# A graph network kernel on one Trainium2 core: in its first stage, x normalized by VectorE and ScalarE alone, and the degree work regrouped

## The chip, the cores and the metric

One core of a Trainium2 chip runs the whole kernel. The metric is the device time of one execution in microseconds (us), taken as the median of several runs. One further execution was recorded by the hardware profiler; the page and the trace quoted here come from it.

The engines are named PE (TensorE), DVE (VectorE), ACT (ScalarE), POOL (GpSimd) and SP (SyncE). Each runs its own instructions in order, and semaphores join them.

## What is computed

Two residual layers over a graph of 6250 nodes with 128 features and 206,250 edges, sorted by destination (the second layer's edge features are summed per destination and pass through a three-layer perceptron). Only the first half of the first layer meets the change:

```python
h = relu(layernorm(x))                    # x: 6250 x 128
H = h @ W.T + b
H = (H - mean(H, 0)) * rsqrt(var(H, 0) + 1e-5) * gamma + beta
deg_hat = 1.0 + segment_sum(ones, dst, 6250)
dinv = rsqrt(deg_hat)
out = segment_sum(H[src] * (dinv[src] * dinv[dst])[:, None], dst, 6250) + H * (dinv * dinv)[:, None]
x = x + relu(out)
```

## The kernel before

The kernel is a row of blocks; each ends only when every engine has reached its end. The first block (lines 392 to 761) does three things at once. The second (lines 926 on) prepares tables and edge lists, then a long loop does the edge sums, and a last block does the perceptron.

**The chunks of x.** x lies in on-chip memory as 49 columns of 128 nodes, in 13 chunks of four columns (chunk 12 has one). After the row statistics (to L129), each chunk is normalized into one of four ring slots (`h_ring`), four instructions of 128x128 a chunk. Before, chunks 2, 6 and 10 are normalized by POOL (L489), chunks 3, 5, 7 and 9 by ACT (L660) and chunks 0, 1, 4, 8, 11 and 12 by DVE (L563). PE transposes the chunk (`turn_h`, L738), ACT takes relu into `ht_ring` (L673), PE multiplies with the weights (`apply_linear`, L750), ACT saves the product (L677), and DVE takes its batch statistics (`bn_part`, L588). A ring slot is free again when PE has transposed the chunk four before.

**The degrees.** For nine batches of edges DVE makes a 0/1 matrix (`make_hot`, L274), in four buffers taken in turn, and PE counts it with nine matmuls of one column (`count`, L309). A buffer can be filled again only after the counts of the batch four before:

```python
def make_hot(v, b):
    if b >= HOTS:
        v.wait_ge(counted, DB * (b - HOTS + 1))
```

Then, for three thirds r, DVE makes `low_hot` (`make_low`, L286) and `block_hot` (`make_blocks`, L291) and multiplies the latter by the counts (`weigh_blocks`, L296), and PE places each third with 27 matmuls (`place_degrees`, L316). The sum goes into `dinv` (L625), DVE's last instruction of the block.

**The order** is written out by hand. PE's loop over c takes `turn_h(c)`, then `apply_linear(c - 1)`, then the counts that `COUNT_AT` lists for c; all 81 placing matmuls come after the loop:

```python
COUNT_AT = {1: (0, 1), 2: (2,), 3: (3,), 5: (4,), 6: (5,), 7: (6,), 8: (7,), 9: (8,)}
for c in range(CHUNKS + 1):
    if c < CHUNKS: turn_h(c)
    if 1 <= c: apply_linear(c - 1)
    for b in COUNT_AT.get(c, ()): count(pe, b, ps_y)
place_degrees(pe, ps_x)
```

ACT's loop normalizes chunk c + 2 (if it is ACT's) ahead of the relu of chunk c and the save of chunk c - 1. DVE's order is the list of calls at L568 to L625: hots stand one at a time between normalized chunks, `weigh_degrees` stands near the end, and the last six `bn_part` follow it. POOL clears the half of `acc` that held x (L495) when all chunks are normalized.

Of the kernel before, what the change touches and what calls it, by code (L numbers as in the profile page):

```python
# [11 lines left out]
ALU = mybir.AluOpType  # L12
# [3 lines left out]
P = 128  # L16
# [6 lines left out]
CP = CT * WT  # L23
WC = 96
R = 3
# [8 lines left out]
def gnn_kernel(nc, x, src, dst, edge_attr, w_gcn, b_gcn, gamma, beta, u, w1, b1, w2, b2, w3, b3, out):  # L34
# [26 lines left out]
    def width(c):  # L61
        return min(BC, NB - c * BC)
# [9 lines left out]
    with ExitStack() as ctx:  # L72
# [211 lines left out]
        def make_low(v, r):  # L284
            whole = [CP, P, S]
            return v.tensor_tensor(low_hot[r][:], node_low[:, r * S:(r + 1) * S].unsqueeze(1).to_broadcast(whole),  # L286
                                   iota_node[:], ALU.is_equal)
# [21 lines left out]
                pe.matmul(ps_tally[0:CP, k:k + 1], hot[b % HOTS][:, c].rearrange("p n t -> p (n t)"), ones_col[:],  # L309
                          start=True, stop=True).then_inc(counted, 1)  # L310

        def place_degrees(pe, ps_degree):
            for r in range(R):
                pe.wait_ge(low_made, r + 1)
                for c in range(S):
                    pe.matmul(ps_degree[:, 0:NB], low_hot[r][:, :, c], block_hot[:, r, :, c],  # L316
                              start=(r == 0 and c == 0), stop=(r == R - 1 and c == S - 1)).then_inc(placed_deg, 1)

        with ExitStack() as scope:
# [39 lines left out]

            (eps_ok, counting, dst_in, w_in, zeroed, ident_ok, consts, pen_ok, tiles_ok,  # L360
             groups_ok, turned, turn_read, lims, chosen, by_ok, rows_t, chunks_ok, slots_t, dve_step, pool_step, var_ok,
             root_ok, norm_ok, w_turned, wg_ready, h_by_dve, h_by_pool, h_by_act, h_turned, ht_ready, lin_ready, lin_saved, bn_ok,
             minus_ok) = (sem(n, scope) for n in
                "eps_ok counting dst_in w_in zeroed ident_ok consts pen_ok tiles_ok "
                "groups_ok turned turn_read lims chosen by_ok rows_t chunks_ok slots_t dve_step pool_step var_ok "
                "root_ok norm_ok w_turned wg_ready h_by_dve h_by_pool h_by_act h_turned ht_ready lin_ready lin_saved bn_ok "
                "minus_ok".split())
            W_LOADS = 7
            CONSTS = 7

            BY_POOL, BY_ACT = (2, 6, 10), (3, 5, 7, 9)
            BY_DVE = tuple(c for c in range(CHUNKS) if c not in BY_POOL + BY_ACT)

            def h_is_ready(pe, c):
                for made, ready in ((BY_DVE, h_by_dve), (BY_POOL, h_by_pool), (BY_ACT, h_by_act)):
                    if c in made:
                        pe.wait_ge(ready, made.index(c) + 1)

            def h_slot_is_free(engine, c):
                if c >= HELD_H:  # L380
                    engine.wait_ge(h_turned, c - HELD_H + 1)

            COUNT_AT = {1: (0, 1), 2: (2,), 3: (3,), 5: (4,), 6: (5,), 7: (6,), 8: (7,), 9: (8,)}
            assert BATCHES == 9
            ROW_LOADS = 6
            EVEN = GB // 16 * 16
# [5 lines left out]
            with nc.Block() as block:  # L392
# [30 lines left out]
                def _(pool):  # L423
# [57 lines left out]
                                   allow_small_or_imprecise_dtypes=True))  # L481
                    link(pool.memset(degs[:], 0.0))
                    link(pool.memset(over[:], 0.0))
                    pool.wait_ge(norm_ok, 1)
                    for c in BY_POOL:
                        h_slot_is_free(pool, c)
                        for k in range(width(c)):
                            n = c * BC + k
                            ins = pool.tensor_scalar(h_ring[:, c % HELD_H, k, :], xs[:, n, :], rstd[:, n:n + 1],  # L489
                                                     shift[:, n:n + 1], ALU.mult, ALU.add)  # L490
                        ins.then_inc(h_by_pool, 1)
                    pool.wait_ge(h_by_pool, len(BY_POOL))
# [6 lines left out]
                def _(v):  # L499
# [57 lines left out]
                    def normalize(c):  # L557
                        if c not in BY_DVE:
                            return
                        h_slot_is_free(v, c)  # L560
                        for k in range(width(c)):
                            n = c * BC + k
                            ins = v.tensor_scalar(h_ring[:, c % HELD_H, k, :], xs[:, n, :], rstd[:, n:n + 1],  # L563
                                                  shift[:, n:n + 1], ALU.mult, ALU.add)
                        ins.then_inc(h_by_dve, 1)

# [8 lines left out]
                    low_nodes(v, link)  # L575
                    make_hot(v, 2)
                    make_hot(v, 3)
                    normalize(2)
                    normalize(3)
                    v.tensor_copy(chunk_start[:], chunk_row[:, 0, :].rearrange("a (r s) -> a s r", r=R))  # L580
                    link(v.tensor_tensor(chunk_row[:, 1, :], chunk_row[:, 1, :], chunk_row[:, 0, :], ALU.subtract))
                    link(v.tensor_reduce(span_row[:, 1:2], chunk_row[:, 1, :], AX.X, ALU.max))
                    link(v.tensor_scalar(span_row[:, 0:2], span_row[:, 0:2], 0.0, None, ALU.max))
                    v.tensor_copy(span_int[:], span_row[:, 0:2])

                    def bn_part(c):
                        v.wait_ge(lin_saved, c + 1)
                        return v.bn_stats(bstats[:, c, :], h_t[:, c * NC:min(N, (c + 1) * NC)])  # L588

                    normalize(4)  # L590
                    make_hot(v, 4)
                    normalize(5)
                    make_hot(v, 5)
                    make_low(v, 0)
                    normalize(6)
                    make_hot(v, 6)
                    bn_part(0)
                    make_low(v, 1)
                    normalize(7)
                    make_hot(v, 7)  # L600
                    bn_part(1)
                    make_low(v, 2)
                    normalize(8)
                    make_hot(v, 8)
                    bn_part(2)
                    make_blocks(v, 0)
                    normalize(9)
                    bn_part(3)
                    make_blocks(v, 1)
                    normalize(10)  # L610
                    bn_part(4)
                    for c in range(11, CHUNKS):
                        normalize(c)
                        bn_part(c - 6)
                    v.wait_ge(w_in, 16 * W_LOADS)
                    find_scale(v, link)
                    link(make_blocks(v, 2))
                    weigh_degrees(v, link, ps_y)
                    for c in range(CHUNKS - 6, CHUNKS):
                        ins = bn_part(c)  # L620
                    link(ins)
                    v.bn_aggr(bn[:, 0:2], bstats[:].rearrange("p c k -> p (c k)")).then_inc(bn_ok, 1)
# [5 lines left out]
                def _(act):  # L628
# [27 lines left out]
                    def normalize(c):  # L656
                        h_slot_is_free(act, c)
                        for k in range(width(c)):
                            n = c * BC + k
                            ins = act.activation(h_ring[:, c % HELD_H, k, :], xs[:, n, :], ACT.Identity,  # L660
                                                 scale=rstd[:, n:n + 1], bias=shift[:, n:n + 1])
# [22 lines left out]
                def _(pe):  # L684
# [46 lines left out]
                    def turn_h(c):  # L731
                        h_is_ready(pe, c)
                        if c >= 2:
                            pe.wait_ge(ht_ready, c - 1)
                        else:
                            pe.wait_ge(turn_read, 2 * R)
                        for k in range(width(c)):
                            ins = pe.transpose(ps_turn[c % 2][:, k * P:(k + 1) * P], h_ring[:, c % HELD_H, k, :], ident[:])  # L738
                        ins.then_inc(h_turned, 1)

                    def apply_linear(c):
# [12 lines left out]
                    for c in range(CHUNKS + 1):  # L754
# [1152 lines left out]
```

## Time and profile before

| | us |
|---|---|
| median of 3 runs | 744.25 |
| the three runs | 744.25, 744.35, 734.72 |
| the profiled execution | 733.88 |
| its span, first to last instruction | 731.9 |
| PE busy in the span | 672.4 (92%) |
| DVE busy | 565.3 (77%) |
| ACT busy | 456.6 (62%) |
| POOL busy | 148.8 (20%) |

The first block takes the first 61.4 us of the span, the second block and the start of the loop the time to about 128, the loop runs to about 666, and the last block fills the rest. The profiled execution lies 1.98 us above its own span. A duration in a row is the time from start to end of an instruction or a merged group; an engine takes the next instruction a little before the end of the one ahead, so the time that an instruction holds its engine is better read from start to start.

### The profile page before, as it was taken

What the parts mean: (1) busy time and instruction counts of PE and PEld (TensorE: products, weight loads), DVE (VectorE), ACT (ScalarE), POOL (GpSimd) and SP (SyncE); (2) the same over time, 40 slices, a digit from 0 to 9 for tenths busy, and PEclk for the clock granted to TensorE, in tenths of its full rate; (3) what the DMA queues carried; (4) which work ended last, traced back from release to release, by engine and by line L of the source; (5) the groups of instructions that cost most, each with busy time, mean ns of one, the idle gap of its engine ahead of it and who ended that gap; (6) DMA issues with size and microseconds to landing.
All of it is one profiled execution on the core that took longest, in us unless ns stands there. A gap on an engine that the chain in (4) does not pass through costs nothing. (4 is left out here: it accounts for less than half of the span.)

```text
span 731.9 us, 21543 instructions
## 1 busy us (share of the span) xinstructions
PE 672.4 (92%) x9010; PEld 576.5 (79%) x9010; DVE 565.3 (77%) x1114; ACT 456.6 (62%) x811; POOL 148.8 (20%) x184
## 2 busy tenths in 40 slices
PE   3996665899999999999999999989999999998997
PEld 2766554688898888888888988979889888896554
DVE  7997945988888888888898888488888898845632
ACT  4382562676666666666766666376666766666862
POOL 8363811111111110011111111020000000003622
PEclk9996665999999999999999999999999999999999
DMA  9004300656555544445555555365455555660122
GB/s 260 11 1 170 118 13 2 221 213 217 217 218 216 194 178 174 178 174 183 209 215 215 215 215 202 136 220 211 175 179 185 210 215 215 215 172 5 33 68 76
DMA packets 64972, 119.75 MB, mean 164 GB/s; under 512 B 3170, under 2 KB 22832, under 8 KB 64900
## 3 DMA queue, kind: packets, MB, share of 16 engines
q1 hardware_dynamic: 63332, 117.82, 45.9%
q0 software_dynamic: 576, 1.12, 0.6%
q8 instruction: 34, 0.56, 0.3%
q10 hardware_dynamic: 1008, 0.07, 0.1%
q14 instruction: 22, 0.18, 0.1%
HBM read 115.81 MB, written 4.03 MB: 164 GB/s over the span
## 5 line engine op out<-in xcount | busy, mean ns | idle before, releaser
L1568 PE MATMUL ps_product<-counts_sb,table_sb 128*128 128x240 f16 (+1 forms) x2646 | 408.7, 261 | 0.0
L1387 ACT CAST counts_sb<-ps_counts 128x588 f16<-128x588 f32 x524 | 335.9, 649 | 103.3 <-PE ps_counts L1558 59.9
L1558 PE MATMUL ps_counts<-key_hot,lo_hot 128*128 128x147 bf16 x2096 | 385.0, 232 | 14.8 <-DVE key_hot L1436 6.2
L1568 PEld LDWEIGHTS ps_product<-counts_sb,table_sb 128*128 128x128 f16 x2646 | 240.4, 97 | 8.1
L1558 PEld LDWEIGHTS ps_counts<-key_hot,lo_hot 128*128 128x128 bf16 x2096 | 198.2, 98 | 59.8 <-ACT counts_sb L1387 17.5
L1436 DVE TENSOR_TENSOR key_hot<-key,iota_key 128x1176 bf16<-128x1176 f16 x262 | 200.4, 765 | 0.0
L1431 DVE TENSOR_TENSOR lo_hot<-src_lo,iota_key 128x1024 bf16<-128x1024 f16 x262 | 181.0, 691 | 17.1 <-PE ps_counts L1558 12.6
L1371 POOL TENSOR_SCALAR place_hot<-iota_c,slot_now 128x96 f32<-128x96 f32 x81 | 60.9, 765 | 472.0 <-PE ps_place L1604 456.0
L1447 DVE TENSOR_TENSOR attr_hot<-rel,iota_w 128x640 f32<-128x640 int16 x81 | 66.9, 826 | 55.3 <-PE ps_sums L1578 55.3
L1578 PE MATMUL ps_sums<-attr,attr_hot 128*32 128x128 f32 x3240 | 95.3, 276 | 0.0
L1578 PEld LDWEIGHTS ps_sums<-attr,attr_hot 128*32 128x32 f32 x3240 | 87.9, 111 | 4.5 <-issue 4.1
L1396 ACT COPY sums_sb<-ps_sums 128x384 f32<-128x384 f32 x27 | 12.9, 478 | 88.1 <-PE ps_sums L1578 88.1
L1477 DVE TENSOR_TENSOR acc<-acc,ps_place 128x96 f32 x81 | 20.5, 254 | 20.6 <-PE ps_place L1604 12.2
L1767 DVE TENSOR_TENSOR y_ring<-ps_three,x_ring 128x512 f32<-128x512 f32 (+1 forms) x13 | 8.6, 660 | 29.4 <-PE ps_three L1877 24.1
L933 POOL DMA_INDIRECT src_raw<-src_padded,begin_int x17 | 21.3, 1252 | 5.4 <-issue 4.9
L1604 PE MATMUL ps_place<-place_hot,sums_sb 128*128 128x96 f32 x162 | 22.0, 272 | 0.0
L1745 POOL TENSOR_TENSOR x_ring<-attr,b_rows 128x512 f32<-128x512 f32 (+1 forms) x13 | 15.6, 1204 | 25.7 <-DVE y_ring L1767 25.7
L867 ACT ACTIVATE attr<-attr,nodes_below 128x128 f32<-128x128 f32 x49 | 20.2, 497 | 0.8 <-DVE nodes_below L858 0.8
L1604 PEld LDWEIGHTS ps_place<-place_hot,sums_sb 128*128 128x128 f32 x162 | 20.2, 191 | 0.0
L1032 ACT ACTIVATE table_sb<-ps_rows,dinv 128x128 f16<-128x128 f32 x49 | 13.9, 380 | 9.5 <-PE ps_rows L955 7.8
L1138 DVE SCALAR_TENSOR_TENSOR table_sb<-ps_rows,dinv,table_sb 128x128 f16<-128x128 f32 x49 | 13.8, 340 | 7.7 <-ACT table_sb L1032 7.7
L1814 ACT ACTIVATE z_ring<-ps_one,cols 128x512 f32<-128x512 f32 (+1 forms) x13 | 8.7, 672 | 16.0 <-PE ps_one L1866 16.0
(280 smaller groups left out, 541.6 us busy)
## 6 DMA issues: line engine op xcount, KB each, us to landing
attr<-in_edge_attr_dram SPq DMA_DIRECT2D x80, 1280.0 KB, 10.5
acc<-in_x_dram SPq DMA_DIRECT2D x4, 768.0 KB, 9.7
attr<-in_x_dram SPq DMA_DIRECT2D x12, 256.0 KB, 5.2
out_dram<-y_ring SPq DMA_DIRECT2D x12, 256.0 KB, 2.3
src_padded<-in_src_dram SPq DMA_DIRECT2D x1, 805.5 KB
attr<-in_edge_attr_dram SPq DMA_DIRECT2D x2, 320.0 KB, 7.9
attr<-in_edge_attr_dram SPq DMA_DIRECT2D x1, 640.0 KB, 3.9
raw_d<-in_dst_dram SPq DMA_DIRECT2D x1, 480.0 KB
```

What stands on the lines that cost most here:

```text
L867: ins = act.activation(h2_ring[:, c % 2, k * P:(k + 1) * P], x_again[:, n, :], ACT.Relu, scale=rstd[:, n:n + 1], bias=shift[:, n:n + 1])
L933: pool.indirect_dma_start(src_raw[:, k, :], None, src_elements, bass.IndirectOffsetOnAxis(ap=begin_int[:, k:k + 1], axis=0))\
L1371: pool.tensor_scalar(place_hot[:, n % R, :], iota_c[:], slot_now[:, kind, s:s + 1], None, ALU.is_equal).then_inc(place_hots, 1)
L1387: act.copy(counts_sb[s % 2][:].rearrange("p h (n t) -> p h n t", n=WN) [:, :, :, k * QUAD:(k + 1) * QUAD], ps_counts[n % 2][:, :, 0:KEYS]. ...
L1431: v.tensor_tensor(lo_hot[:, n % HELD], src_lo[:, tiles].rearrange("p (b c) -> p b c", c=2).unsqueeze(2) .to_broadcast(whole), iota_lo[:].u ...
L1436: v.tensor_tensor(key_hot[:, n % HELD], key[:, tiles].rearrange("p (b c) -> p b c", c=2).unsqueeze(2) .to_broadcast(whole), iota_key[:].un ...
L1447: v.tensor_tensor(attr_hot[:, r], rel[:, r, :, s * CG:(s + 1) * CG].unsqueeze(3) .to_broadcast(whole), iota_w[:].unsqueeze(1).unsqueeze(1) ...
L1477: v.tensor_tensor(win, win, ps_place[:, kind * WC:(kind + 1) * WC], ALU.add)\
L1558: ins = pe.matmul(ps_counts[quad % 2][:, c, 0:KEYS], lo_hot[:, held, pair, :, q % 2], key_hot[:, held, pair, :, q % 2], start=True, stop=True)
L1568: ins = pe.matmul(ps_product[side][:, 0:SLOTS] if tiles == TS else product, table_sb[:, h, low, :], counts_sb[side][:, h, :] if tiles == T ...
L1578: ins = pe.matmul(ps_sums[g * W:(g + 1) * W, j * P:(j + 1) * P], attr_hot[:, j, t, g, :], attr[:, j * CG + g, t * P:(t + 1) * P], start=(t ...
L1604: pe.matmul(ps_place[:, j * WC:(j + 1) * WC], sums_sb[:, j, :], place_hot[:, j, :], start=True, stop=True).then_inc(placed, 1)
```

## The change

POOL's three chunks go to the other two engines: ACT has five chunks (2, 3, 5, 8, 11) and normalizes its first two at once, DVE has eight (0, 1, 4, 6, 7, 9, 10, 12). DVE makes hots 4 to 8 in a row behind chunk 4, and PE counts them two batches at a time, at other places of its loop. `make_low`, `make_blocks` and `weigh_blocks` are done third by third between chunks, each `make_blocks` followed by a wait for its own end. The matmuls of a third are issued by PE inside its loop, behind chunks 9, 11 and 12. The small work on `chunk_start` and `span_int` moves behind the last normalized chunk. `h_of(c, k)` is the old slice of `h_ring` under a name. The diff, without the edits of semaphore names and of that slice:

```diff
-        def place_degrees(pe, ps_degree):
-            for r in range(R):
+        def place_degrees(pe, ps_degree, kinds):
+            for r in kinds:
                 pe.wait_ge(low_made, r + 1)
...
-            BY_POOL, BY_ACT = (2, 6, 10), (3, 5, 7, 9)
-            BY_DVE = tuple(c for c in range(CHUNKS) if c not in BY_POOL + BY_ACT)
+            BY_ACT = (2, 3, 5, 8, 11)
+            BY_DVE = tuple(c for c in range(CHUNKS) if c not in BY_ACT)
...
-            COUNT_AT = {1: (0, 1), 2: (2,), 3: (3,), 5: (4,), 6: (5,), 7: (6,), 8: (7,), 9: (8,)}
+            COUNT_AT = {1: (0, 1), 2: (2, 3), 4: (4, 5), 5: (6, 7), 6: (8,)}
+            DEGREES_AT = {9: 0, 11: 1, 12: 2}
...
-                    pool.wait_ge(norm_ok, 1)
-                    for c in BY_POOL:
-                        h_slot_is_free(pool, c)
-                        for k in range(width(c)):
-                            n = c * BC + k
-                            ins = pool.tensor_scalar(h_ring[:, c % HELD_H, k, :], xs[:, n, :], rstd[:, n:n + 1],
-                                                     shift[:, n:n + 1], ALU.mult, ALU.add)
-                        ins.then_inc(h_by_pool, 1)
-                    pool.wait_ge(h_by_pool, len(BY_POOL))
...
                     make_hot(v, 2)
                     make_hot(v, 3)
-                    normalize(2)
-                    normalize(3)
+
+                    def bn_part(c):
+                        v.wait_ge(lin_saved, c + 1)
+                        return v.bn_stats(bstats[:, c, :], h_t[:, c * NC:min(N, (c + 1) * NC)])
+
+                    normalize(4)
+                    for b in range(4, BATCHES):
+                        make_hot(v, b)
+                    make_low(v, 0)
+                    link(make_blocks(v, 0))
+                    normalize(6)
+                    bn_part(0)
+                    bn_part(1)
+                    normalize(7)
+                    make_low(v, 1)
+                    bn_part(2)
+                    v.wait_ge(counted, CC)
+                    link(v.tensor_copy(tally[:], ps_y[0:CP, 0:CC]))
+                    weigh_blocks(v, 0)
+                    normalize(9)
+                    normalize(10)
+                    link(make_blocks(v, 1))
+                    weigh_blocks(v, 1)
+                    bn_part(3)
+                    bn_part(4)
+                    make_low(v, 2)
+                    link(make_blocks(v, 2))
+                    weigh_blocks(v, 2)
+                    normalize(12)
+                    for c in range(5, 8):
+                        bn_part(c)
                     v.tensor_copy(chunk_start[:], chunk_row[:, 0, :].rearrange("a (r s) -> a s r", r=R))
...
-                    normalize(4)
-                    make_hot(v, 4)
-                    normalize(5)
-                    make_hot(v, 5)
-                    make_low(v, 0)
-                    normalize(6)
-                    make_hot(v, 6)
-                    bn_part(0)
-                    make_low(v, 1)
-                    normalize(7)
-                    make_hot(v, 7)
-                    bn_part(1)
-                    make_low(v, 2)
-                    normalize(8)
-                    make_hot(v, 8)
-                    bn_part(2)
-                    make_blocks(v, 0)
-                    normalize(9)
-                    bn_part(3)
-                    make_blocks(v, 1)
-                    normalize(10)
-                    bn_part(4)
-                    for c in range(11, CHUNKS):
-                        normalize(c)
-                        bn_part(c - 6)
                     v.wait_ge(w_in, 16 * W_LOADS)
                     find_scale(v, link)
-                    link(make_blocks(v, 2))
-                    weigh_degrees(v, link, ps_y)
-                    for c in range(CHUNKS - 6, CHUNKS):
+                    for c in range(8, CHUNKS):
                         ins = bn_part(c)
...
                     normalize(BY_ACT[0])
+                    normalize(BY_ACT[1])
                     for c in range(CHUNKS + 1):
-                        if c + 2 in BY_ACT[1:]:
+                        if c + 2 in BY_ACT[2:]:
                             normalize(c + 2)
...
                         for b in COUNT_AT.get(c, ()):
                             count(pe, b, ps_y)
-                    place_degrees(pe, ps_x)
+                        if c in DEGREES_AT:
+                            place_degrees(pe, ps_x, (DEGREES_AT[c],))
```

## Rows read from the trace of the kernel before

**Rows 1.** Engines by stretch: span, busy us, granted clock; first row names the columns.

```profile
core 0: us, PE busy (x) PEld busy (x) DVE busy (x) ACT busy (x) POOL busy (x), PEclk, DMA share, GB/s
23.20:58.70 35.50, 34.74 (x229) 25.08 (x229) 34.91 (x83) 21.26 (x43) 17.16 (x13) 1.00 0.00 1
58.70:61.40 2.70, 2.45 (x27) 2.24 (x25) 0.61 (x5) 0.29 (x1) 0.00 (x0) 0.65 0.00 0
61.40:128.00 66.60, 39.47 (x374) 31.94 (x378) 45.80 (x137) 31.78 (x84) 27.19 (x25) 0.60 0.25 83
```

**Rows 2.** Timeline of DVE: start, us, line, operation, tiles, count, idle before.

```profile
30.95 0.24 DVE L580 COPY chunk_start<-chunk_row 1x81 f32<-1x81 f32 x1
...
31.90 1.09 DVE L563 TENSOR_SCALAR h_ring<-acc,rstd,shift 128x128 f32<-128x128 f32 x4
32.92 1.33 DVE L274 TENSOR_TENSOR deg_hot<-drel,iota_deg 128x1080 bf16<-128x1080 int16 x2
34.18 2.01 DVE L286 TENSOR_TENSOR low_hot<-node_low,iota_node 120x3456 f16<-120x3456 f16 x1
36.14 0.75 DVE L274 TENSOR_TENSOR deg_hot<-drel,iota_deg 128x1080 bf16<-128x1080 int16 x1
36.81 0.68 DVE L588 BATCH_NORM_STATS2 bstats<-acc 128x6 f32<-128x512 f32 x1
37.41 2.00 DVE L286 TENSOR_TENSOR low_hot<-node_low,iota_node 120x3456 f16<-120x3456 f16 x1
...
42.50 1.23 DVE L563 TENSOR_SCALAR h_ring<-acc,rstd,shift 128x128 f32<-128x128 f32 x4
...
51.44 0.87 DVE L291 TENSOR_TENSOR block_hot<-node_block,iota_node 120x1323 f16<-120x1323 f16 x1
52.35 0.25 DVE L301 CAST tally<-ps_y 120x81 f16<-120x81 f32 x1
52.63 2.44 DVE L296 TENSOR_TENSOR block_hot<-block_hot,tally 120x1323 f16<-120x1323 f16 x3
...
58.25 0.51 DVE L622 BATCH_NORM_AGGREGATE bn<-bstats 128x2 f32<-128x78 f32 x1
...
61.19 0.21 DVE L625 TENSOR_TENSOR dinv<-dinv,ps_x 128x49 f32<-128x49 f32 x1 [2.05 <-PE ps_x L316]
```

**Rows 3.** Timeline of PE, same columns.

```profile
31.02 1.91 PE L309 MATMUL ps_y<-ones_col,deg_hot 128*120 128x1 bf16 x18
32.80 1.09 PE L738 MATMUL turn<-ident,h_ring 128*128 128x128 f32 x4
33.69 1.91 PE L750 MATMUL turn<-ht_ring,wg_t 128*128 128x512 f32 x2
35.39 0.71 PE L309 MATMUL ps_y<-ones_col,deg_hot 128*120 128x1 bf16 x9
35.96 0.63 PE L738 MATMUL turn<-ident,h_ring 128*128 128x128 f32 x4
36.43 1.02 PE L750 MATMUL turn<-ht_ring,wg_t 128*128 128x512 f32 x2
37.29 0.61 PE L309 MATMUL ps_y<-ones_col,deg_hot 128*120 128x1 bf16 x9
...
53.57 7.59 PE L316 MATMUL ps_x<-block_hot,low_hot 120*128 120x49 f16 x81
```

**Rows 4.** Timeline of ACT, same columns.

```profile
36.22 1.64 ACT L660 ACTIVATE h_ring<-acc,shift,rstd 128x128 f32<-128x128 f32 x4
37.76 0.58 ACT L673 ACTIVATE ht_ring<-turn 128x512 f32<-128x512 f32 x1
```

**Rows 5.** Timeline of POOL, same columns.

```profile
25.44 1.96 POOL L489 TENSOR_SCALAR h_ring<-acc,rstd,shift 128x128 f32<-128x128 f32 x4 [4.15 <-DVE shift L129]
34.00 6.71 POOL L489 TENSOR_SCALAR h_ring<-acc,rstd,shift 128x128 f32<-128x128 f32 x4 [6.60 <-PE turn L738]
...
49.68 5.40 POOL L495 MEMSET acc<- 128x6346 f32 x1 [4.73 <-DVE h_ring L563]
```

More of the change, by code:

```diff
@@ L361, in gnn_kernel @@
              groups_ok, turned, turn_read, lims, chosen, by_ok, rows_t, chunks_ok, slots_t, dve_step, pool_step, var_ok,
-             root_ok, norm_ok, w_turned, wg_ready, h_by_dve, h_by_pool, h_by_act, h_turned, ht_ready, lin_ready, lin_saved, bn_ok,
+             root_ok, norm_ok, w_turned, wg_ready, h_by_dve, h_by_act, h_turned, ht_ready, lin_ready, lin_saved, bn_ok,
              minus_ok) = (sem(n, scope) for n in
@@ L365, in gnn_kernel @@
                 "groups_ok turned turn_read lims chosen by_ok rows_t chunks_ok slots_t dve_step pool_step var_ok "
-                "root_ok norm_ok w_turned wg_ready h_by_dve h_by_pool h_by_act h_turned ht_ready lin_ready lin_saved bn_ok "
+                "root_ok norm_ok w_turned wg_ready h_by_dve h_by_act h_turned ht_ready lin_ready lin_saved bn_ok "
                 "minus_ok".split())
@@ L369, in gnn_kernel @@
             CONSTS = 7
-            BY_POOL, BY_ACT = (2, 6, 10), (3, 5, 7, 9)
-            BY_DVE = tuple(c for c in range(CHUNKS) if c not in BY_POOL + BY_ACT)
+            BY_ACT = (2, 3, 5, 8, 11)
+            BY_DVE = tuple(c for c in range(CHUNKS) if c not in BY_ACT)
             def h_is_ready(pe, c):
-                for made, ready in ((BY_DVE, h_by_dve), (BY_POOL, h_by_pool), (BY_ACT, h_by_act)):
+                for made, ready in ((BY_DVE, h_by_dve), (BY_ACT, h_by_act)):
                     if c in made:
@@ L381, in h_slot_is_free, with h_of @@
                     engine.wait_ge(h_turned, c - HELD_H + 1)
-            COUNT_AT = {1: (0, 1), 2: (2,), 3: (3,), 5: (4,), 6: (5,), 7: (6,), 8: (7,), 9: (8,)}
+            def h_of(c, k):
+                return h_ring[:, c % HELD_H, k, :]
+            COUNT_AT = {1: (0, 1), 2: (2, 3), 4: (4, 5), 5: (6, 7), 6: (8,)}
+            DEGREES_AT = {9: 0, 11: 1, 12: 2}
             assert BATCHES == 9
@@ L562, in normalize @@
                             n = c * BC + k
-                            ins = v.tensor_scalar(h_ring[:, c % HELD_H, k, :], xs[:, n, :], rstd[:, n:n + 1],
+                            ins = v.tensor_scalar(h_of(c, k), xs[:, n, :], rstd[:, n:n + 1],
                                                   shift[:, n:n + 1], ALU.mult, ALU.add)
@@ L584, in _ @@
                     v.tensor_copy(span_int[:], span_row[:, 0:2])
-                    def bn_part(c):
-                        v.wait_ge(lin_saved, c + 1)
-                        return v.bn_stats(bstats[:, c, :], h_t[:, c * NC:min(N, (c + 1) * NC)])
-                    normalize(4)
-                    make_hot(v, 4)
-                    normalize(5)
-                    make_hot(v, 5)
-                    make_low(v, 0)
-                    normalize(6)
-                    make_hot(v, 6)
-                    bn_part(0)
-                    make_low(v, 1)
-                    normalize(7)
-                    make_hot(v, 7)
-                    bn_part(1)
-                    make_low(v, 2)
-                    normalize(8)
-                    make_hot(v, 8)
-                    bn_part(2)
-                    make_blocks(v, 0)
-                    normalize(9)
-                    bn_part(3)
-                    make_blocks(v, 1)
-                    normalize(10)
-                    bn_part(4)
-                    for c in range(11, CHUNKS):
-                        normalize(c)
-                        bn_part(c - 6)
                     v.wait_ge(w_in, 16 * W_LOADS)
                     find_scale(v, link)
-                    link(make_blocks(v, 2))
-                    weigh_degrees(v, link, ps_y)
-                    for c in range(CHUNKS - 6, CHUNKS):
+                    for c in range(8, CHUNKS):
                         ins = bn_part(c)
@@ L659, in normalize @@
                             n = c * BC + k
-                            ins = act.activation(h_ring[:, c % HELD_H, k, :], xs[:, n, :], ACT.Identity,
+                            ins = act.activation(h_of(c, k), xs[:, n, :], ACT.Identity,
                                                  scale=rstd[:, n:n + 1], bias=shift[:, n:n + 1])
@@ L737, in turn_h @@
                         for k in range(width(c)):
-                            ins = pe.transpose(ps_turn[c % 2][:, k * P:(k + 1) * P], h_ring[:, c % HELD_H, k, :], ident[:])
+                            ins = pe.transpose(ps_turn[c % 2][:, k * P:(k + 1) * P], h_of(c, k), ident[:])
                         ins.then_inc(h_turned, 1)
```

## The prediction

> **What bounds the kernel now.** The table of stretches comes first, because a share of the whole span says nothing about one block. It shows that the change touches a block of 61.4 us in which DVE is the full engine: 34.91 of 35.50 us busy between 23.2 and 58.7, against 34.74 for PE and 21.26 for ACT [rows 1]. PE's busy share is a modelled one, and DVE's is not, so I read the order of DVE next. Its timeline has no idle entry worth a word from 23 us until its last instruction, which sat idle 2.05 us until PE's placing matmuls ended; so DVE's own list was through at 61.19 - 2.05 = 59.14 us, and the block ended with PE [rows 2]. PE's timeline shows why: its loop was over at 53.57, and 81 placing matmuls took 7.59 us, 0.094 each [rows 3]. So the block has two ends close together: DVE's list (59.14) and PE's (61.16). A time is gained only if both move, and any wait put into DVE's list is paid in full.
>
> **The change, part by part.** All times are of the profiled execution, 733.88 us (span 731.9), and prices are start to start.
>
> 1. *Chunks 2, 6, 10 leave POOL; DVE has two whole chunks more.* One costs 32.92 - 31.90 = 1.02 us [rows 2]; DVE pays 2.04. ACT pays one more, 1.64 by its row [rows 4], and it has room: 21.26 busy of 35.50 [rows 1]. POOL's own rows leave; what it did there was off the end, as DVE did not wait for it. *Relief:* DVE's chunk that ran beside POOL took 1.23 against 1.09 alone, so 0.1 comes back [rows 2]. POOL suffered more, 6.71 against 1.96 [rows 5], but on no path. I take 0.1; bounds 0 and, if every such instruction beside POOL lost as much, about 1.
>
> The Trainium skill (SBUF — State Buffer, Who interferes with whom) says that VectorE and GpSimd share a port pair as an exclusive lock, and that the one that comes first blocks the other wholly. By that alone POOL's 11.8 us of normalizing could each block DVE, and the relief would be the larger term; the rows show the blocking nearly all on POOL's side.
>
> 2. *Placing by thirds.* The tail goes: DVE's 2.05 us of waiting, if PE is done by the new end. Working below.
>
> 3. *Hots 4 to 8 at once.* This is where I see new waits. Hot b needs the counts of batch b - 4, and those stand in PE's loop behind chunks. The first counts (0 and 1) are in the same place as before, 31.02 to 32.93, and batch 2 ends at 35.39 + 0.71 = 36.10, since what precedes it on PE is unchanged [rows 3]. DVE reaches the place earlier than before: hots 2 and 3 end at 30.95, the work on `chunk_start` that filled 30.95 to 31.90 has moved away, and chunk 4 ends at 31.97 [rows 2]. A hot costs (34.18 - 32.92) / 2 = 0.63. Hot 4 waits 0.1 (half of the first counts), hot 5 waits 0.2 (32.93), and ends at 33.6. Hot 6 waits for batch 2: 36.10 - 33.6 = **2.5**. Hot 7 finds batch 3 counted, which now follows batch 2 on PE, and ends at 37.4. Hot 8 needs batch 4, at c = 4. PE after batch 3: 35.96 + 0.6 = 36.5, then transposes 3 (0.47) and product 2 (0.86), by 35.96, 36.43 and 37.29 [rows 3], at 37.8; transposes 4 at 38.3; product 3 needs ACT's relu of chunk 3, which stands behind ACT's chunk 5 (36.22 to 37.86) and takes 0.58 [rows 4], so it runs 38.4 to 39.3; counts 0.61: 39.9. Hot 8 waits 39.9 - 37.4 = **2.5**. Sum of the waits 5.3. Behind the waiting hot stands all of DVE's list, and PE waits for it: chunk 6 is DVE's.
>
> 4. *Two more waits of `make_blocks` for its own end.* Each costs an overlap of 0.08 and a gap of about 0.04 (0.87 busy, 0.91 to the next) [rows 2]; with two of them 0.2.
>
> 5. *The moved work* (`chunk_start`, thirds, `bn_part`) is the same instructions in another order: no change in DVE's sum.
>
> DVE's new list ends at 59.14 + 2.04 + 5.3 + 0.2 - 0.1 = 66.6, and `dinv` starts there if PE is done. Is it? Chunk 9 is normalized at 40.5 (hot 8's end) + 1.96 (low) + 0.91 (block) + 1.02 + 1.2 (two statistics of 0.60) + 1.02 + 1.96 + 0.6 + 0.28 (tally) + 0.8 (weigh) + 1.02 = 51.3 [rows 2]. From there PE needs, at the speed of 36 us [rows 3]: chunk 9 with a third (0.47 + 0.86 + 27 x 0.094 = 3.9), chunk 10 (1.3), chunk 11 with a third (3.9), chunk 12's transpose, product 11 and the last third (0.1 + 0.86 + 2.5 = 3.5), product 12 (0.3): 64.3, and ACT saves it by about 64.6. DVE asks for it at 66.6 - 0.89 (aggregate to the end of its list) - 0.26 = 65.4 [rows 2]. So the placing is hidden, with 0.8 us to spare. Without that cover it costs what the third rival below says.
>
> *POOL's clearing* waits for chunk 12, which now comes late. Behind it DVE has eight statistics (7 x 0.60 + 0.26), `chunk_start` (0.95) and 0.89, at least 6.3 us; the clearing takes 5.40 [rows 5]. Hidden; if not, its excess would be the new end of the block.
>
> **Sum:** 66.6 against 61.19, **5.4 us slower**: 739.3 in the terms of the profiled execution. Nothing behind the block is edited, so the rest moves along. The runs shown lie at 734.7 and 744.3, and the profiled execution belongs to the lower; their median is 744.25, and I carry the sum there: **749.6 us** (+0.7%).
>
> **Rivals.**
>
> *PE is at speed one chunk earlier.* The same pair of product matmuls held PE 1.70 us at 33.69 and 0.86 at 36.43, and transposes 0.89 and then 0.47 [rows 3], though the granted clock stands at 1.00 (2.4 GHz) over the whole stretch [rows 1]. The change of speed falls just where hot 6 waits. Were PE at its faster rate from 29 us, batch 2 would come some 3 us sooner; hot 6 would not wait and hot 8 at most 2.1: +2.2 us, 746.4. For it: runs of a kernel need not change speed at the same moment. Against: PE's work up to 35 us is unchanged.
>
> *PE falls to half from about 51 us.* PE was almost never without work between 23 and 58.7, and now waits twice for DVE, for chunk 6 (from about 42.8, that is 39.9 with counts 5 to 7, transposes 5 and product 4, to 44.4) and for chunk 9 (about 49.4 to 51.3). At the slower rates PE's end is 51.3 + (0.89 + 1.70 + 2.5) + 2.6 + 5.1 + (0.25 + 1.70 + 2.5) + 0.35 = 68.9; with ACT's save 0.3, the last statistic 0.26 and 0.89, the list ends at 70.3: +9.1, 753.3. The granted clock did fall (mean 0.65 in 58.7 to 61.4, so partly 1.2 GHz) [rows 1], but with PE busy 2.45 of those 2.70 us.
>
> The Trainium skill (TensorE: Matmul & The Clock Gate, HAM oscillation — how this bites in real kernels) says that idle gaps of the engine bring the clock down. By that rule this rival holds; the trace before agrees only in part, as there the clock fell behind a stretch of steady small matmuls.
>
> *PE slow all through the block* from 35.39: nine chunks of 2.6, the counts at 0.95 a batch, placing 7.6; its end would be 35.4 + 1.9 + 23.3 + 2.3 + 4.8 + 7.6 = 75.3 and the list 76.8: +15.6, 759.8, just over 2%.
>
> *The other side: the second block gains.* The mean granted clock is 0.60 from 61.4 to 128, where PE is busy 39.47 of 66.6 us and DVE only 45.80 [rows 1]. If spreading the placing matmuls keeps the clock up, PE's work there shrinks by up to 39.47 x 0.40 = 15.8. From a third of it on the path (5.4) the change is not slower; half of it gives -2.5, 741.8. Against: DVE is busy for two thirds of that time, and none of that block's instructions is edited.
>
> *The change doesn't do what it says:* hots in a row mean nothing if DVE is held by counts anyway. That is the forecast itself; the 2.05 us that placing gives back is then cancelled by the 2.04 of the added chunks.
>
> **How the numbers follow.** The forecast (749.6, between 748 and 751.5 by its own small terms) has 0.50; PE early 0.12; half from 51 us 0.18; half throughout 0.05; the second block's gain 0.10; something else 0.05. The range is 737 to 757 us: the runs before lie 9.6 us apart, and the same sum at the lower level gives 739.3 (742.9 for the second rival). It leaves out the slow end, half of the second block's gain and the unnamed rest. Over and under 2% (14.9 us, about what a measurement of this kernel can tell from no change): faster 0.03, from the far end of the second block's gain; slower 0.06, from PE slow throughout; within 2% 0.91.
>
> **What would show it.** DVE idle some 2.5 us ahead of hot 6 and again ahead of hot 8, released by the counts; DVE's `dinv` without a wait for placing; the block's end near 67; two waits of PE for normalized chunks. The forecast is wrong if the hots run without a gap, if PE's third placing or product 12 still comes last, or if the second block changes length by more than 2 us.

## The result and the profile after

The changed kernel takes **742.69 us**, the median of 42 runs (740.99 to 747.28). The kernel before, in 42 runs beside them, takes 738.36 (734.21 to 745.92): ratio **1.0059, 95% interval 1.0041 to 1.0077**, or 4.3 us slower. The profiled executions lie further apart: 740.6 (span 738.5) against 733.88 (span 731.9), 6.6 to 6.7 us. A ratio compares runs made side by side and leaves out those more than 1.5% above a kernel's fastest, so it need not be the quotient of two medians.

Where in the span those 6.6 us lie can be read from three marks: the start of `dinv`, which ends the first block, the loop's first `attr_hot`, and the end.

| profiled execution | first block ends | second block | rest |
|---|---|---|---|
| before | 61.19 | 57.03 | 613.68 |
| after | 68.01 | 57.24 | 613.25 |

All of it is in the first block, +6.8. Its engines by stretch, which answers to [rows 1] (span, then busy us of each engine, granted clock, DMA share, GB/s):

```profile
core 0: us, PE busy (x) PEld busy (x) DVE busy (x) ACT busy (x) POOL busy (x), PEclk, DMA share, GB/s
23.50:59.20 35.70, 31.34 (x222) 23.05 (x222) 32.03 (x70) 22.41 (x45) 1.54 (x1) 1.00 0.00 1
59.20:65.00 5.80, 3.33 (x31) 2.82 (x29) 5.49 (x16) 1.11 (x3) 3.86 (x1) 1.00 0.00 0
65.00:68.20 3.20, 0.00 (x0) 0.00 (x0) 3.12 (x10) 0.29 (x1) 0.00 (x0) 0.62 0.00 0
68.20:128.00 59.80, 33.17 (x300) 27.82 (x301) 39.34 (x127) 28.91 (x80) 27.17 (x25) 0.64 0.29 93
```

PE has nothing left to do after 62.5, while DVE is busy to the end: DVE's list alone now sets the end. DVE was idle for 35.70 - 32.03 = 3.7 us of the first stretch, where before it was idle for 0.6. Its timeline, which answers to [rows 2] (start, us, line, operation, tiles, count, idle before):

```profile
32.29 1.35 DVE L274 TENSOR_TENSOR deg_hot<-drel,iota_deg 128x1080 bf16<-128x1080 int16 x2
34.43 1.35 DVE L274 TENSOR_TENSOR deg_hot<-drel,iota_deg 128x1080 bf16<-128x1080 int16 x2 [0.80 <-PE ps_y L309]
38.35 0.72 DVE L274 TENSOR_TENSOR deg_hot<-drel,iota_deg 128x1080 bf16<-128x1080 int16 x1 [2.56 <-PE ps_y L309]
38.99 2.02 DVE L286 TENSOR_TENSOR low_hot<-node_low,iota_node 120x3456 f16<-120x3456 f16 x1
...
59.25 0.23 DVE L604 COPY chunk_start<-chunk_row 1x81 f32<-1x81 f32 x1
59.41 0.22 DVE L605 TENSOR_TENSOR chunk_row<-chunk_row 1x81 f32<-1x81 f32 x1
59.67 0.22 DVE L606 TENSOR_REDUCE span_row<-chunk_row 1x1 f32<-1x81 f32 x1
59.92 3.15 DVE L607 TENSOR_SCALAR span_row<-span_row 1x2 f32<-1x2 f32 x1
63.11 0.16 DVE L608 CAST span_int<-span_row 1x2 int32<-1x2 f32 x1
...
68.01 0.19 DVE L618 TENSOR_TENSOR dinv<-dinv,ps_x 128x49 f32<-128x49 f32 x1
```

Two things are to be seen. The hots wait twice, 0.80 + 2.56 = 3.36 us, released by the counts. And L607, an operation on two numbers, takes 3.15 us. In the kernel before the same instruction, with no clearing beside it, took 0.16:

```profile
31.63 0.16 DVE L583 TENSOR_SCALAR span_row<-span_row 1x2 f32<-1x2 f32 x1
```

L607 ends as POOL's clearing ends, 57.66 + 5.40 = 63.06 (POOL's timeline, answering to the last of [rows 5]):

```profile
57.66 5.40 POOL L490 MEMSET acc<- 128x6346 f32 x1 [36.07 <-DVE h_ring L558]
```

PE's timeline, answering to [rows 3]:

```profile
29.53 2.01 PE L744 MATMUL turn<-ht_ring,wg_t 128*128 128x512 f32 x2
31.34 1.26 PE L309 MATMUL ps_y<-ones_col,deg_hot 128*120 128x1 bf16 x18
32.46 0.63 PE L732 MATMUL turn<-ident,h_ring 128*128 128x128 f32 x4
32.93 1.02 PE L744 MATMUL turn<-ht_ring,wg_t 128*128 128x512 f32 x2
...
42.99 0.66 PE L732 MATMUL turn<-ident,h_ring 128*128 128x128 f32 x4 [1.89 <-DVE h_ring L558]
...
49.82 0.66 PE L732 MATMUL turn<-ident,h_ring 128*128 128x128 f32 x4 [1.80 <-DVE h_ring L558]
...
59.66 2.62 PE L316 MATMUL ps_x<-block_hot,low_hot 120*128 120x49 f16 x27
62.10 0.43 PE L744 MATMUL turn<-ht_ring,wg_t 128*128 128x128 f32 x2
```

A pair of products takes 2.01 at 29.53 and 1.02 from 32.93 on: PE came to its faster rate at about 31.7 here, and at 35.4 or a little later before [rows 3]. It waits for chunks 6 and 9, and is done at 62.5, 5.5 us ahead of `dinv`.

The path, from DVE's list end before (59.14): + 0.3 (the list began later, the sums of normalizing at 22.53 against 22.23) + 2.04 (two chunks) + 3.36 (hots) + 2.99 (L607, 3.15 - 0.16) + 0.2 (links) = 68.0; measured 68.01. The 2.05 us of waiting for placing [rows 2] is gone, as the change wanted.

### The profile page after: what moved, and what is told of

Read it like the earlier page. It is cut to its first block and busy times, and to the rows that moved or that the text cites. A ratio compares the mean times of both kernels' runs of the same rounds, so it can differ in the third digit from the quotient of the medians.

```text
span 738.5 us, 21542 instructions
## 1 busy us (share of the span) xinstructions
PE 669.0 (91%) x9010; PEld 574.7 (78%) x9010; DVE 570.4 (77%) x1122; ACT 458.9 (62%) x815; POOL 136.9 (19%) x172
```

## The experiments

### Is it the clearing that holds L607?

One kernel keeps the clearing and writes the two numbers one at a time:

```diff
-link(v.tensor_scalar(span_row[:, 0:2], span_row[:, 0:2], 0.0, None, ALU.max))
-v.tensor_copy(span_int[:], span_row[:, 0:2])
+v.tensor_scalar(span_row[:, 0:1], span_row[:, 0:1], 0.0, None, ALU.max)
+link(v.tensor_scalar(span_row[:, 1:2], span_row[:, 1:2], 0.0, None, ALU.max))
+for k in range(2):
+    v.tensor_copy(span_int[:, k:k + 1], span_row[:, k:k + 1])
```

> The maximum over span_row and the copy to span_int, each one DVE instruction on two elements, are each written as two instructions on one element; all else as changed. Theory (POOL's clear of acc holds a port that DVE's two-element instruction needs, so that DVE stood from 59.92 to 63.07 until the clear ended at 63.06): none of the one-element instructions is held, each takes about 0.15 us, DVE's last instruction of the block moves from 68.0 to about 65.2 and the span of 738.5 falls by about 2.8, to 735.7. Rival (the instruction waits for something else, such as the reduction ahead of it or the slow end of an earlier write): one of the one-element instructions is held until the clear has ended all the same, and block and span stay within 0.5 us.

DVE's and POOL's timelines of that kernel:

```profile
59.80 0.14 DVE L607 TENSOR_SCALAR span_row<-span_row 1x1 f32<-1x1 f32 x1
59.87 0.13 DVE L608 TENSOR_SCALAR span_row<-span_row 1x1 f32<-1x1 f32 x1
60.04 0.20 DVE L610 CAST span_int<-span_row 1x1 int32<-1x1 f32 x2
...
65.00 0.19 DVE L620 TENSOR_TENSOR dinv<-dinv,ps_x 128x49 f32<-128x49 f32 x1
```

```profile
57.53 5.40 POOL L490 MEMSET acc<- 128x6346 f32 x1 [35.98 <-DVE h_ring L558]
```

The clearing is as long as ever and runs beside all of this; the instructions are not held, and the block ends 3.0 us earlier (65.00). Median 740.69 of 10 runs, 2.0 below that of after; ratio to before 1.0016 (0.9972 to 1.0061).

The second leaves out the clearing of all but the last 74 columns, so that x stays in the others and is added into the sums, and leaves L607 as it was:

```diff
-pool.memset(acc[:, 1, :], 0.0)
+pool.memset(acc[:, 1, NB * P:], 0.0)
```

> POOL clears only the last 74 of the 6346 columns of acc's second half, so x stays in the others and is added into the sums. DVE's list is the changed kernel's, with its two-element instruction. Theory (port held by the clear): the instruction at L607 takes 0.16 us where it took 3.15, DVE's last instruction of the block comes at about 65.0 and the span falls by about 3.0. Rival (something else holds it): it takes about 3.1 us again and nothing moves.

```profile
64.16 0.16 DVE L607 TENSOR_SCALAR span_row<-span_row 1x2 f32<-1x2 f32 x1
```

L607 is back at 0.16. Its block still ended at 69.25, for another reason: in this execution, the slowest of its ten, PE came to speed only at 40.4 us, and the hots waited 0.46 + 0.18 + 2.75 + 0.18 + 3.91 = 7.5. Median 740.91; ratio 1.0012 (0.9966 to 1.0057).

The converse puts the five `chunk_start` and span instructions of the kernel before behind its last normalized chunk, beside the clearing, and moves nothing else:

```diff
-v.tensor_copy(chunk_start[:], chunk_row[:, 0, :].rearrange("a (r s) -> a s r", r=R))
...
 for c in range(11, CHUNKS):
     normalize(c)
     bn_part(c - 6)
+v.tensor_copy(chunk_start[:], chunk_row[:, 0, :].rearrange("a (r s) -> a s r", r=R))
...
```

> The kernel before, with one edit: the five instructions on chunk_start and span_int stand behind the last normalized chunk, as in the changed kernel. POOL's clear ran from 49.68 to 55.08 there. Theory (the clear holds the two-element instruction): L583 starts at about 50.7 and is held until the clear ends, about 4.3 us; the weighing and the placing move back by as much, and the block ends about 4 us later, the span at about 736. Rival (the long instruction of the changed kernel belongs to its other edits): L583 takes 0.16 us, and the block ends where it did, near 61.4.

DVE's timeline of it, then POOL's:

```profile
49.49 0.23 DVE L610 COPY chunk_start<-chunk_row 1x81 f32<-1x81 f32 x1
...
50.17 4.32 DVE L613 TENSOR_SCALAR span_row<-span_row 1x2 f32<-1x2 f32 x1
54.52 0.16 DVE L614 CAST span_int<-span_row 1x2 int32<-1x2 f32 x1
...
65.65 0.21 DVE L625 TENSOR_TENSOR dinv<-dinv,ps_x 128x49 f32<-128x49 f32 x1 [2.02 <-PE ps_x L316]
```

```profile
49.08 5.39 POOL L495 MEMSET acc<- 128x6346 f32 x1 [4.73 <-DVE h_ring L563]
```

49.08 + 5.39 = 54.47, where L613 ends (54.49): held 4.2 us. The block ends 4.5 us later than before (65.65), and DVE's list without its last wait as much (63.63 against 59.14). The median (739.47; ratio 1.0, 0.9955 to 1.0045) doesn't show that, because the runs before spread over 10 us themselves; the lowest of its ten runs, 739.09, lies 5.0 above the lowest of the runs before beside them, 734.13. So it is the clearing and the two elements together; either one taken away frees DVE. What else ran beside the clearing was not held: an element alone, a copy of 81, the statistics of `acc`.

### Are the hot waits a matter of four buffers, and of PE's speed?

Nine buffers, so that no hot waits for one:

```diff
-HOTS = 4
+HOTS = 9
```

> Nine buffers for the hots in place of four, so that no hot waits for a count; all else as changed, with the clear and the two-element instruction. Theory (the hots' waits, 0.80 and 2.56 us in the changed kernel's trace, stand in DVE's full list and are paid in full): no idle time of DVE ahead of the hots, the list ends 3.4 us earlier, at about 64.6, the block too; the clear starts earlier by as much, so L607 is held by about 3 us again. Rival (DVE only meets PE's pace at the next place): the waits come back ahead of the statistics or of a free slot of h_ring, and less than 1 us is gained.

```profile
32.30 3.24 DVE L274 TENSOR_TENSOR deg_hot<-drel,iota_deg 128x1080 bf16<-128x1080 int16 x5
46.76 0.25 DVE L590 CAST tally<-ps_y 120x81 f16<-120x81 f32 x1 [2.62 <-PE ps_y L309]
59.11 3.14 DVE L607 TENSOR_SCALAR span_row<-span_row 1x2 f32<-1x2 f32 x1
67.18 0.19 DVE L618 TENSOR_TENSOR dinv<-dinv,ps_x 128x49 f32<-128x49 f32 x1
```

The five hots run in one piece, as said. But in this execution PE came to speed only at 40.1, and DVE waited 2.62 for the same counts further on, at the tally, so that the block ended only 0.8 earlier: here it went as the rival had it. The execution took 741.05, one of the two slowest of ten; the median, 737.61, is 5.1 below that of after (ratio to before 0.9984, 0.9937 to 1.0031). In most runs, then, the kernel gains more than this trace shows; none of them was profiled, so where those 5.1 us lie is not shown.

How long the hots wait goes with the moment at which PE comes to its faster rate, over five executions with four buffers. The moment is read from the pair of products (1.91 or 1.02) and from the 18 counts (1.91 or 1.10; after's 1.26 at 31.34 has the change within it):

| execution | PE's faster rate from about | hots wait |
|---|---|---|
| after | 31.7 | 0.80 + 2.56 = 3.4 |
| after, once more | 31.3 | 0.55 + 2.57 = 3.1 |
| single elements | 31.5 | 0.74 + 2.57 = 3.3 |
| two chunks to POOL | 36.3 | 0.18 + 2.46 + 2.48 = 5.1 |
| small clearing | 40.4 | 7.5 |

### What the two chunks cost DVE

Chunks 6 and 9 go to POOL, with its loop of the kernel before (left out of the cut):

```diff
-BY_ACT = (2, 3, 5, 8, 11)
+BY_POOL, BY_ACT = (6, 9), (2, 3, 5, 8, 11)
```

> The changed kernel with chunks 6 and 9 given back to POOL; nothing else. Theory (each chunk on DVE is 1.02 us of a list that sets the end): DVE's work between hot 8 and its last instruction falls by 2.0 us, and PE gets chunks 6 and 9 before DVE would have made them, so the block ends about 2 us earlier than with the changed kernel at the same moment of PE's change of speed. Rival (POOL and DVE hold each other up at the shared port): the DVE instructions beside POOL's grow by 1 us or more in sum, POOL's chunk 6 takes over 4 us and PE's wait for it stays, and less than 1 us comes back.

POOL's timeline, then DVE's:

```profile
34.69 1.75 POOL L493 TENSOR_SCALAR h_ring<-acc,rstd,shift 128x128 f32<-128x128 f32 x4 [12.81 <-PE turn L741]
41.63 3.91 POOL L493 TENSOR_SCALAR h_ring<-acc,rstd,shift 128x128 f32<-128x128 f32 x4 [5.20 <-PE turn L741]
```

```profile
40.57 0.72 DVE L274 TENSOR_TENSOR deg_hot<-drel,iota_deg 128x1080 bf16<-128x1080 int16 x1 [2.48 <-PE ps_y L309]
41.21 2.02 DVE L286 TENSOR_TENSOR low_hot<-node_low,iota_node 120x3456 f16<-120x3456 f16 x1
...
68.21 0.19 DVE L627 TENSOR_TENSOR dinv<-dinv,ps_x 128x49 f32<-128x49 f32 x1
```

Behind hot 8 the list takes 68.21 - 41.21 = 27.0 us; in after it takes 68.01 - 38.99 = 29.0. The two chunks are worth the 2.0 us of the forecast. The hots' later counts took it back in this execution, where PE was at speed only from 36.3; median 742.03 (ratio 1.0039, 0.9992 to 1.0085).

### Why the runs before lie 10 us apart

Two more profiled executions of the kernel before and one of after:

> The kernel before, unchanged, looked at once more. Theory (what differs from run to run is when PE gets to 2.4 GHz, and PE ends the block): the end of the block follows that moment; a time near 734 goes with PE at speed by 35 us and an end near 61.4, a time near 738 with about 44 us and 64.7, one of 742 or more with a later moment still or a second slow stretch and an end beyond 67. Rival (the spread arises behind the block): the block ends near 61.4 whatever the time.

> The same kernel once more, for a second moment of PE's change of speed; expectations as for the first.

> The changed kernel, unchanged, looked at once more. Theory: DVE's waits ahead of the hots sum to 3.4 us where PE is at speed by 31 us, 5.1 to 5.3 by 36 and 7.5 by 40, and L607 is held about 3.1 us in each; the block ends at 68.2 plus what the waits exceed 3.4. Rival (the hold was an accident of one execution): L607 takes 0.16 us.

| execution | time | POOL's chunk 6 | PE waits for it | first block ends | second block | rest |
|---|---|---|---|---|---|---|
| before | 733.88 | 6.71 | 0 | 61.19 | 57.03 | 613.68 |
| before, second | 741.88 | 8.05 | 1.68 | 68.13 | 57.03 | 614.74 |
| before, third | 744.23 | 10.25 | 3.88 | 70.59 | 57.03 | 614.88 |
| after | 740.6 | - | - | 68.01 | 57.24 | 613.25 |
| after, second | 741.74 | - | - | 67.88 | 57.00 | 614.92 |

The second block is the same everywhere to 0.3 us. Of the 10.6 us between the first and the third execution of before, 9.4 arise in the first block and 1.2 in the rest. The two executions of after differ by the rest alone, and what spreads its 42 runs over 6.3 us is not shown. PE in the second execution of before:

```profile
32.66 1.02 PE L750 MATMUL turn<-ht_ring,wg_t 128*128 128x512 f32 x2
...
41.02 0.85 PE L738 MATMUL turn<-ident,h_ring 128*128 128x128 f32 x4 [1.68 <-POOL h_ring L489]
41.67 1.91 PE L750 MATMUL turn<-ht_ring,wg_t 128*128 128x512 f32 x2
...
55.53 1.92 PE L750 MATMUL turn<-ht_ring,wg_t 128*128 128x512 f32 x2
```

and DVE in it:

```profile
54.89 0.25 DVE L301 CAST tally<-ps_y 120x81 f16<-120x81 f32 x1 [2.44 <-PE ps_y L309]
...
68.13 0.21 DVE L625 TENSOR_TENSOR dinv<-dinv,ps_x 128x49 f32<-128x49 f32 x1 [5.34 <-PE ps_x L316]
```

Here PE was at its faster rate from about 31, so it reached chunk 6 before POOL had it, and waited. The end of the block does not follow the moment of the faster rate alone: PE was early here, and the time was lost in a second slow stretch. Behind the wait for chunk 6 its products took 1.9 again, until 58, with the granted clock at 0.50 from 43 to 58 (1.2 GHz); PE's list grew, and DVE waited 5.34 us for placing. The third execution did the same behind a wait of 3.88. After has no chunk on POOL, and its clock row stands at 1.00 to 65, though PE had a wait of 1.89 as well; with the small clearing a wait of the same 1.89, at 47.23, was followed by products of 1.89. Why the clock fell behind some waits and not behind others these runs don't tell.

In all three executions of before PE ends the block, since `dinv` waits for the placing: 2.05 us in the quick one, 5.3 in the other two, where DVE's list is longer too (2.44 us of waiting at the tally, in the second). The change takes this end away: DVE is done last, and PE 5.5 us ahead of it. So 68.0 in after stands against 61.19 in the quick execution, but against 68.13 and 70.59 in the others.

POOL's chunks alone do not make the spread. The kernel before with late span instructions keeps them, and its ten runs lie between 739.09 and 741.24, while 10 of the 31 runs before beside them lie at 742 or above. In its profile PE was at its faster rate from about 31, waited 0.73 us for POOL's chunk 6, and stayed fast:

```profile
40.16 0.66 PE L738 MATMUL turn<-ident,h_ring 128*128 128x128 f32 x4 [0.73 <-POOL h_ring L489]
40.65 1.02 PE L750 MATMUL turn<-ht_ring,wg_t 128*128 128x512 f32 x2
```

What makes the runs of before that were not profiled slow, those near 738 above all, is open. Lowest against lowest the change costs 740.99 - 734.21 = 6.8, as in the traces; highest against highest 1.4.

### Keeping PE at speed

If a late faster rate is what the slow runs suffer from, idle transposes in PE's early waits should remove them. Added to the kernel before:

```diff
+def stir(times):
+    for _ in range(times):
+        pe.transpose(ps_x[:, P:2 * P], ident[:], ident[:])
 pe.wait_ge(ident_ok, 1)
+stir(40)
...
         turn_rows(k)
+        stir(3)
```

> The kernel before with the same idle turning of ident on PE and nothing else. Theory (in the kernel before PE ends the block, so a late change of PE's speed goes straight into the time, and its runs spread over 734 to 746): with PE at speed by 27 us the runs gather near 732 to 735, and the median falls from 738.1 by 3 us or more. Rival (the spread comes from somewhere else, such as the second block): spread and median stay.

The median is 744.17 (ratio 1.0006, 0.9952 to 1.006), so no gain is seen. The transposes did not test the theory, though, as they did not keep PE at speed: in the profiled execution (738.0) the granted clock was 0.93 from 20 to 24 us and 0.50 from 24 to 44. The block ended at 64.46, 3.3 us later than in the quick execution. So a late rate does cost time, but the slowest profiled executions, the second and third above, had it early.

### A version without the three costs

Single elements, nine buffers, and one chunk more on ACT:

```diff
-BY_ACT = (2, 3, 5, 8, 11)
+BY_ACT = (2, 3, 5, 7, 9, 11)
...
-normalize(7)
 make_low(v, 1)
 bn_part(2)
+normalize(8)
```

> The changed kernel with three edits: one-element instructions for the maximum and the copy, nine buffers for the hots, and chunks 7 and 9 with ACT in place of 8, so that DVE has six whole chunks and ACT six. Theory (the block is DVE's list plus what holds it): 68.0 - 3.0 (no hold) - 3.4 (no waits of the hots) - 1.0 (one chunk less) = 60.6 for the last DVE instruction if PE is at speed by about 31 us, some 0.8 before that of the kernel before, span about 731; where PE gets to speed only at 40, a wait for the last counts ahead of the tally of up to 2.6. Median near 735, below the 738.1 of the kernel before. Rival (PE is then the end of the block, as in the kernel before): the last placing matmul ends the block after 61.4, and the median stays within 1 us of before.

DVE's timeline of it:

```profile
32.60 3.24 DVE L274 TENSOR_TENSOR deg_hot<-drel,iota_deg 128x1080 bf16<-128x1080 int16 x5
...
44.36 0.24 DVE L590 CAST tally<-ps_y 120x81 f16<-120x81 f32 x1
...
60.86 0.19 DVE L620 TENSOR_TENSOR dinv<-dinv,ps_x 128x49 f32<-128x49 f32 x1
```

DVE waits nowhere, the block ends at 60.86, and the median is **735.15** (733.33 to 740.09): ratio to before **0.9931, 0.9888 to 0.9973**. It beats both kernels: after stood at 1.0059 against the same kernel before, with an interval (from 1.0041) that lies wholly above. Lowest against lowest it is 1.0 us ahead of the kernel before beside it (733.33 and 734.31); the rest of the gain lies in the slower runs.

With the transposes as well:

> As e6, and PE turns ident 40 times while it waits for the first loads, and three times behind each of the six groups of row transposes; the result of these goes nowhere. Theory (the runs differ because PE gets to 2.4 GHz at different moments between 31 and 41 us): PE is at speed by 27 us in every run, the spread of the runs shrinks from about 4 to under 2 us, and the median falls by another 1 to 2 us against e6. Rival (the moment isn't set by what PE did before 27 us, or it falls again during the row transposes and slot sums): spread and median as in e6.

Block 62.31 (waits of 0.77 at the tally and 0.84 for ACT; the clock was at 0.50 from 26 to 31 and 0.51 from 31 to 36); median 734.0, ratio 0.9925 (0.9882 to 0.9968): no different from the version without, and the runs still spread over 5.7 us (732.66 to 738.32). With more of them, also behind the slot sums and ahead of the first chunk:

> As e7, with more idle turning of ident: twice behind each pair of the slot sums, six times ahead of the last of them and five times ahead of the first chunk. Theory (the clock fell again at 24 to 26 us in e7 and e8 because the slot sums are small): PE is at 2.4 GHz when the chunks begin, no wait of DVE for counts, the list ends near 60.5, and the runs lie within 2 us, with a median of 733 or less. Rival (the clock falls all the same, or the added work delays the chunks): as e7, 734.0 with a spread of 6.

Now the clock held 1.00 from 24 to 60 us and the block ended at 60.47, but the rest behind the second block took 616.71, and the median is 735.43 (ratio 0.9946, 0.9906 to 0.9987), with runs from 733.58 to 737.95: an early rate kept throughout did not bring the 733 or less that was expected. What made the rest 1.8 us and more longer than in any other execution is open.

## Where the forecast held, and where it failed

*The direction and most of its working held.* Slower, by 0.59% where 0.7% was forecast; DVE's list became the only end, `dinv` no longer waited for placing, PE waited for chunks 6 and 9, the second block kept its length, and the two chunks cost 2.0 us. The block's end, forecast at 66.6, came at 68.0. That 0.59% comes so near to 0.7% is luck: terms missed in both directions, and the base was wrong.

Two steps failed, the hiding of the clearing and the carrying of the sum to the median, and one term was mis-sized.

*The first step that failed:* POOL's clearing, of which it said "the clearing takes 5.40 [rows 5]. Hidden". The clearing did end before DVE's list. But cover was weighed only for the clearing's own length, not for what it does to the work that covers it: it held L607 for 2.99 us, which is all of the gap between 66.6 and 68.0 and more. The moved work was counted as "the same instructions in another order: no change in DVE's sum"; moved beside the clearing, one of them took twenty times as long.

The Trainium skill (SBUF — State Buffer, Who interferes with whom) says that `tensor_scalar` and copies can take the port pair shared with GpSimd, and that whichever engine has it blocks the other wholly. The 3.15 and 4.32 us of the two-element instruction, each to the end of the clearing, agree. The forecast weighed that rule against normalizing alone. The Trainium skill (VectorE: DVE Perf Modes, Mode 2×_2P — use both read ports for one tensor) makes that mode depend on an outermost dimension that is even, or odd and equal in source and destination; the two elements that were held and the single ones that were not (0.13 to 0.14) fit that. The copy of 81, 0.23 us beside the clearing, was not held either; 81 is odd, and whether its source, read as 27 rows of 3, counts as equal is not shown.

*The mis-sized term:* hots, forecast 5.3, measured 3.36 in after's profile. Hot 8's 2.5 came out (2.56), though both ends of that wait lay 1.6 us earlier than forecast; hot 6's 2.5 came to 0.80. The forecast's own first rival, PE at speed one chunk earlier, is what this execution did, though its waits came to 3.4 and not 2.1. Where PE came to speed near the moment that the forecast assumed (36.3, two chunks to POOL), the waits were 5.1. The terms so missed in opposite directions: - 1.9 on the hots, + 3.0 on L607, + 0.3 on the list's beginning.

*The second step that failed:* the base. "Their median is 744.25, and I carry the sum there" added 5.4 us to the median of three runs. That of 42 is 738.36, and this makes most of the distance between 749.6 and 742.69: 5.9 of 6.9 us. It was wrong in kind, too. The sum was made from the quick execution, 733.88, in which PE ended the block only 2.05 us behind DVE's list, and only 11 of the 42 runs of before lie at or below 735.1. "POOL suffered more, 6.71 against 1.96 [rows 5], but on no path" was true of that execution; in the second and third POOL's chunk 6 held PE for 1.68 and 3.88 us, PE was slow afterwards, and it ended the block. Their blocks ended at 68.13 and 70.59, so after's, at 68.0, costs nothing against them, and 5.4 us were not to be added to a median that lies among such runs. The median moved by 4.3 and not by 6.6, between the two. Whether it is the leaving of POOL's chunks that removes the slow endings was not tried by itself, and the late span instructions show a narrow spread with them kept.

*The other rivals:* PE did not fall to half at 51 us in either profile of after (the small-clearing execution fell from 47.9 to 54.7); PE was not slow throughout; and the second block gained nothing, 57.24 against 57.03.

## What to carry to other kernels

Work that hides a long POOL instruction has to be looked through for DVE instructions that it can hold: here one of two elements cost 3 us, and writing the elements one by one took 0.1 us more than the unheld pair. Where an engine's list is full, a producer that runs ahead needs a buffer for each batch it makes, as a wait for one is paid; the gain is lost where the list must wait for the same counts further on, as at the tally in the profile with nine buffers. And before a sum is carried to a median, see how late each engine ends the stage in the slower runs too: a change can remove an end that lies much later there than in the one profiled execution.

## What was not expected of the hardware

- A 1x2 instruction of DVE took 3.15, 3.14, 3.14, 3.14 and 4.32 us beside a POOL clearing, always to its end, in five executions of four kernels; on single elements 0.13 to 0.14.
- PE came to its faster rate anywhere from 31 to 41 us in kernels whose work up to there is the same or nearly so; and in four of them it was at half again for 7 to 20 us of the block, behind waits of PE: the second and third of before, the small clearing, and the late span instructions (0.50 from 56 to 64).
- The row of the granted clock can miss that: after shows 1.00 before 31 us, while its pair of products takes 2.01 there; the same stretch of the second execution, with 1.86, shows 0.50. The duration of one matmul shape was the better witness.
